# One-hot products of 11, 15 and 17 nodes, and a last LayerNorm with residual in two VectorE operations

**Profiler page.** The page is one execution under the profiler, slowest core; times in us unless marked ns, Lnnn a source line. Parts: engine busy times, 40 slices in busy tenths (PEclk is TensorE's granted clock), DMA queues, the critical chain, the costliest instruction groups (busy, mean ns, idle before and its releaser), DMA issues.

```text
span 831.8 us, 14503 instructions
## 1 busy us (share of the span) xinstructions
PE 740.3 (89%) x4571; PEld 679.4 (82%) x4571; DVE 525.4 (63%) x1186; ACT 437.5 (53%) x916; POOL 540.1 (65%) x535
## 2 busy tenths in 40 slices
PE   1258979998998999899899999989999599999992
PEld 1247969997997999799799989979997499999992
DVE  6486656665665666666566566656642558777872
ACT  5346665555556555655555655565550374544450
POOL 5587777777777677777777777777710146656552
PEclk9999999999999999999999999999999799999996
DMA  8933333333333333333333333333305100000000
GB/s 265 328 115 92 100 101 97 97 99 102 96 96 96 96 96 89 89 97 94 100 96 97 91 95 96 96 89 96 97 26 203 52 2 18 21 25 25 18 20 29
DMA packets 38623, 75.64 MB, mean 91 GB/s; under 512 B 7918, under 2 KB 22782, under 8 KB 38554
## 3 DMA queue, kind: packets, MB, share of 16 engines
q0 software_dynamic: 19968, 54.55, 22.7%
q1 hardware_dynamic: 18074, 19.41, 7.2%
q10 hardware_dynamic: 512, 0.85, 0.4%
HBM read 68.30 MB, written 6.48 MB: 90 GB/s over the span
## 4 chain that ended last, share of the span: by engine, by line
PE 67%; DVE 7%; issue 7%; ACT 6%; POOL 4%; ACTq 3%; DMA 3%; DVEq 1%; SPq 0%; POOLq 0%
PE ps L1185 33%; PE ps L1168 17%; PE ps L1129 5%; PE ps L1131 5%; PE ps L1130 5%; POOL gath L426 3%; DVE lo L832 3%; DMA gath<-xn_d,idx_col 2%; ACTq L584 2%; ACT hi L573 1%; ACTq L579 1%; ACT ring L586 1%; ACT xn L551 1%; DVE ps L842 1%; DMA src_rows<-in_src_dram 1%
## 5 line engine op out<-in xcount | busy, mean ns | idle before, releaser
L426 POOL DMA_INDIRECT gath<-xn_d,idx_col x416 | 435.3, 1046 | 151.4 <-issue 126.6
L1185 PE MATMUL ps<-w,ring 128*128 128x256 f32 (+1 forms) x1600 | 377.7, 387 | 14.2 <-ACT ring L586 14.2
L1185 PEld LDWEIGHTS ps<-w,ring 128*128 128x128 f32 (+1 forms) x1600 | 297.5, 191 | 57.1 <-ACT ring L586 16.2
L832 DVE SCALAR_TENSOR_TENSOR lo<-gath,norm_col,hi 128x256 fp32r<-128x256 f32 x416 | 185.0, 481 | 134.1 <-ACT hi L573 134.1
L1168 PE MATMUL ps<-sel,hi 128*128 128x272 f32 x832 | 197.9, 320 | 33.6 <-DVE lo L832 33.4
L586 ACT ACTIVATE ring<-ps 128x896 f32 (+1 forms) x139 | 129.8, 934 | 185.1 <-DVE ps L842 184.7
L573 ACT ACTIVATE hi<-gath,norm_col 128x256 fp32r<-128x256 f32 x416 | 181.2, 502 | 17.8 <-DMA gath<-xn_d,idx_col 17.8
L1168 PEld LDWEIGHTS ps<-sel,hi 128*128 128x128 f32 x832 | 139.4, 193 | 44.3 <-issue 37.7
L1168 PE MATMUL ps<-sel,lo 128*128 128x272 f32 x832 | 175.1, 292 | 0.0
L826 DVE TENSOR_TENSOR sel<-iota,key_win 128x816 fp32r<-128x816 f32 (+1 forms) x139 | 139.0, 1000 | 0.0
L1168 PEld LDWEIGHTS ps<-sel,lo 128*128 128x128 f32 x832 | 133.0, 192 | 0.0
(11 more groups left out here) (154 smaller groups left out, 564.9 us busy)
## 6 DMA issues: line engine op xcount, KB each, us to landing
gath<-xn_d,idx_col POOLq DMA_INDIRECT x416, 2.8
w<-in_L_gnn_weight_dram SPq DMA_DIRECT2D x16, 256.0 KB, 5.9
w_all<-in_L_ffn_W_dram SPq DMA_DIRECT2D x8, 512.0 KB, 7.8
out_dram<-o SPq DMA_DIRECT2D x12, 256.0 KB, 2.2
x<-in_x_dram SPq DMA_DIRECT2D x2, 640.0 KB, 7.9
xn_d<-xn SPq DMA_DIRECT2D x2, 640.0 KB, 3.3
w_raw<-in_L_ffn_W_dram SPq DMA_DIRECT2D x2, 512.0 KB, 4.1
x<-in_x_dram SPq DMA_DIRECT2D x1, 768.0 KB, 8.2
```

The costliest lines, as they stand in the source:

```text
L426: nc.gpsimd.indirect_dma_start(out=gath[:, slot, :], out_offset=None, in_=xn_d, in_offset=bass.IndirectOffsetOnAxis(ap=idx_flat[:, j:j + 1 ...
L832: V.scalar_tensor_tensor(out=lo[:, j % (2 * GT), :], in0=gath[:, j % (4 * GT), :], scalar=norm_flat[:, j:j + 1], in1=hi[:, j % (2 * GT), : ...
L1185: done = mm(bank[4 + t % 2][0:n, 0:D], agg[:, h, r, col:col + n], w[:, r, h, :], start=k == 0, stop=k == UNITS - 1)
```

**Old kernel.**

| | before |
|---|---|
| median of 3 runs | 830.08 us (830.01 to 832.11) |
| the profiled execution's own time | 833.62 us |
| its span in the profile | 831.8 us |
| granted TensorE clock, mean | 0.974 |
| busy: PE, PE weight load | 740.3 us (89%), 679.4 us (82%) |
| busy: DVE, ACT, POOL | 525.4 us (63%), 437.5 us (53%), 540.1 us (65%) |
| the gathers (L426), 416 of them | 435.3 us busy on POOL |
| one-hot products (L1168), 832 of hi and 832 of lo | 197.9 and 175.1 us busy on PE |
| transform passes (L1185), 1600 | 377.7 us busy on PE |

**Task.**

```python
def gnn(h, weight, norm, src, dst, rel_type):
    transformed = jnp.einsum('ni,rio->rno', h, weight)      # 16 relations, 256 x 256
    msg = transformed[rel_type, src] * norm
    return segment_sum(msg, dst, num_segments=h.shape[0])

def ffn(x, Wr, br, W1, b1, W2, b2, gamma, beta):            # 8 experts, d_ff 512, top 2
    logits = jnp.mean(x, axis=1) @ Wr + br                  # one routing for the whole sequence
...
    h = gelu(jnp.einsum('nd,edf->enf', xf, W1) + b1[:, None, :])
    y = jnp.einsum('enf,efd->end', h, W2) + b2[:, None, :]
    out = jnp.einsum('ne,end->nd', w_dense, y).reshape(B, S, D)
    return layer_norm(out + x, gamma, beta)

x = x + gnn(layernorm(x), L0_gnn_weight, edge_weight1, src, dst, edge_type_16)
x = x + ffn(layernorm(x)[None], L0_ffn_Wr, ...)[0]
```

**Patch.** One-hot products write 11, 15 and 17 nodes (176, 240 and 272 columns) in place of 17 each, at places 0, 5 and 11 in place of 0, 4 and 11; the whole window stays 28 nodes, and the equality test still makes 272 columns for each tile. The last LayerNorm was: VectorE subtract and multiply by the reciprocal root, then GpSimd times gamma, plus beta, plus x. It becomes: GpSimd adds beta to x in place ahead of it, and VectorE does (z - mean) * gamma and then * rstd + (x + beta). ScalarE copies the high part of w2 after the Gelus of the first group in place of ahead of the Gelu table load. The order of the last two groups' stores becomes the plain one.

```diff
--- before.py
+++ after.py
@@ -35,11 +35,11 @@
 
 
 
-WIN = 17
-WK = WIN * N_RELS
-PLACE = (0, 4, 11)
-GN = PLACE[-1] + WIN
-GN_LAST = PLACE[1] + WIN
+WINS = (11, 15, 17)
+PLACE = (0, 5, 11)
+WK = max(WINS) * N_RELS
+GN = PLACE[-1] + WINS[-1]
+GN_LAST = PLACE[1] + WINS[1]
 
 
 
@@ -294,8 +294,8 @@
         ffn1_done, gelu_done, ghi_ready, glo_ready = sem("ffn1_done"), sem("gelu_done"), sem("ghi_ready"), sem("glo_ready")
         ffn2_done, xlb_ready, z_ready, stat3_ready, mv3_ready = (
             sem("ffn2_done"), sem("xlb_ready"), sem("z_ready"), sem("stat3_ready"), sem("mv3_ready"))
-        rstd3_ready, zn_ready, o_ready = sem("rstd3_ready"), sem("zn_ready"), sem("o_ready")
-        fin_step, o_by_dve = sem("fin_step"), sem("o_by_dve")
+        rstd3_ready, zg_ready, xb_ready, o_ready = (
+            sem("rstd3_ready"), sem("zg_ready"), sem("xb_ready"), sem("o_ready"))
         out_written = [sem("out_written0"), sem("out_written1")]
 
         HALVES = (slice(0, D_FF // 2), slice(D_FF // 2, D_FF))
@@ -359,12 +359,7 @@
                 sp.dma_start(b2_pair[0:1, k, :], b2_in[bass.ds(e, 1), :]).then_inc(b2_got, 16)
 
             def store_out(gi, b, full_group):
-                if isinstance(gi, int) and gi == NG - 2:
-                    sp.wait_ge(o_by_dve, 3)
-                elif isinstance(gi, int) and gi == NG - 1:
-                    sp.wait_ge(o_ready, NG - 1)
-                else:
-                    sp.wait_ge(o_ready, gi + 1)
+                sp.wait_ge(o_ready, gi + 1)
                 if full_group:
                     sp.dma_start(out[bass.ds(gi * TG, TG), :].rearrange("(s p) d -> p s d", p=P),
                                  o[:, b, :, :]).then_inc(out_written[b], 16)
@@ -470,19 +465,10 @@
                 rstd_pool(mv3[:, b, 0:n, 1], rstd3[:, bass.ds(gi * 2, n)], n, minus_half[:, 0:n],
                           rstd3_ready, step_at)
 
-            def finish(gi, b, n):
-
-                pool.wait_ge(zn_ready, gi + 1)
-                if not isinstance(gi, int) or gi >= 2:
-                    pool.wait_ge(out_written[b], gi * 8 - (8 * b))
-                zb, ob = z[:, b, 0:n, :], o[:, b, 0:n, :]
-                bc = lambda a: a[:].unsqueeze(1).to_broadcast([P, n, D])
-                done = 2 * (NG - 2) if isinstance(gi, int) and gi == NG - 1 else gi * 2
-                nc.gpsimd.tensor_tensor(ob, zb, bc(gamma), ALU.mult).then_inc(fin_step, 1)
-                pool.wait_ge(fin_step, done + 1)
-                nc.gpsimd.tensor_tensor(ob, ob, bc(beta), ALU.add).then_inc(fin_step, 1)
-                pool.wait_ge(fin_step, done + 2)
-                nc.gpsimd.tensor_tensor(ob, ob, x[:, bass.ds(gi * 2, n), :], ALU.add).then_inc(o_ready, 1)
+            def add_beta(gi, n):
+                cols = x[:, bass.ds(gi * 2, n), :]
+                nc.gpsimd.tensor_tensor(cols, cols, beta[:].unsqueeze(1).to_broadcast([P, n, D]), ALU.add
+                                        ).then_inc(xb_ready, 1)
 
             pool.wait_ge(xlt_ready, KH * NT + KH)
             nc.gpsimd.tensor_copy(xs_hi[:, 0, :, :], acc[:, :, 0:TG]).then_inc(xshi_ready, 1)
@@ -498,7 +484,7 @@
             add_b2(0, 2)
             base_steps = steps[0]
 
-            def step(gi, b, first=False):
+            def step(gi, b):
 
                 if not isinstance(gi, int) or gi + 2 < NG:
                     pool.wait_ge(ffn1_done, gi * NU + NU)
@@ -506,19 +492,18 @@
                                           ).then_inc(xshi_ready, 1)
                 if not isinstance(gi, int) or gi + 1 < NG:
                     add_b2(gi + 1, 1 if isinstance(gi, int) and gi + 1 == NG - 1 else 2)
-                if not first:
-                    finish(gi - 1, 1 - b, 2)
-                rstd_out(gi, b, 1 if isinstance(gi, int) and gi == NG - 1 else 2, gi + (base_steps + 1))
-
-            step(0, 0, first=True)
+                n = 1 if isinstance(gi, int) and gi == NG - 1 else 2
+                add_beta(gi, n)
+                rstd_out(gi, b, n, gi + (base_steps + 1))
+
+            step(0, 0)
             step(1, 1)
             step(2, 0)
             with pool.Fori(1, 5) as i:
                 step(2 * i + 1, 1)
                 step(2 * i + 2, 0)
             step(11, 1)
-            rstd_out(NG - 1, 0, 1, base_steps + NG)
-            finish(NG - 1, 0, 1)
+            step(12, 0)
 
 
         @block.scalar
@@ -666,15 +651,15 @@
             for k, e in enumerate(chosen):
                 nc.scalar.activation(b1s[:, k * NF:(k + 1) * NF], b1t[:, bass.ds(e * NF, NF)], ACT.Copy
                                      ).then_inc(b1s_ready, 1)
-            for k in range(TOP_K):
+            nc.scalar.activation(warm[:, 1:2], rt[:, 11, 0:1], ACT.Gelu)
+            act.wait_ge(b1s_ready, TOP_K)
+
+            def w2_high(k):
                 act.wait_ge(w2s_ready, k + 1)
                 half = slice(k * NF, k * NF + NF)
                 nc.scalar.activation(w2_hi[:, half, :], w2_raw[:, half, :], ACT.Copy).then_inc(w2hi_ready, 1)
 
-            nc.scalar.activation(warm[:, 1:2], rt[:, 11, 0:1], ACT.Gelu)
-            act.wait_ge(b1s_ready, TOP_K)
-
-            def gelu_group(gi, b):
+            def gelu_group(gi, b, first=False):
                 for u in range(NU):
                     act.wait_ge(ffn1_done, gi * NU + (u + 1))
                     act.wait_ge(glo_ready, gi * NU + (u + 1))
@@ -688,8 +673,10 @@
                         act.wait_ge(ffn2_done, gi * 2)
                     nc.scalar.activation(g_hi[:, b, 2 * u:2 * u + 2, :], g[:, u % 2, :, :], ACT.Copy
                                          ).then_inc(ghi_ready, 1)
-
-            gelu_group(0, 0)
+                    if first and u < TOP_K:
+                        w2_high(u)
+
+            gelu_group(0, 0, first=True)
             gelu_group(1, 1)
             with act.Fori(0, 5) as i:
                 gelu_group(2 * i + 2, 0)
@@ -787,7 +774,12 @@
 
                 a, b = fl[:, 0, :], fl[:, 1, :]
                 after(V.tensor_scalar(a, key_flat, float(N_RELS * N_NODES), None, ALU.is_lt))
-                after(V.scalar_tensor_tensor(out=a, in0=win_flat, scalar=float(WK), in1=a, op0=ALU.is_ge, op1=ALU.mult))
+                for i in range(GT):
+                    V.scalar_tensor_tensor(out=a[:, i:N_TILES:GT], in0=win_flat[:, i:N_TILES:GT],
+                                           scalar=float(N_RELS * WINS[i]), in1=a[:, i:N_TILES:GT], op0=ALU.is_ge,
+                                           op1=ALU.mult).then_inc(dve_meta, 1)
+                meta[0] += GT
+                dve.wait_ge(dve_meta, meta[0])
                 after(V.scalar_tensor_tensor(out=a, in0=win_flat, scalar=0.0, in1=a, op0=ALU.is_lt, op1=ALU.max))
                 n = GT * (NGR - 1)
                 for i in range(GT):
@@ -1073,12 +1065,23 @@
                 last.then_inc(mv3_ready, 1)
 
             def norm_out(gi, b, n):
+
                 dve.wait_ge(rstd3_ready, gi + 1)
+                dve.wait_ge(xb_ready, gi + 1)
                 for s in range(n):
-                    last = V.tensor_scalar(z[:, b, s, :], z[:, b, s, :], mv3[:, b, s, 0:1],
-                                           rstd3[:, bass.ds(gi * 2 + s, 1)], ALU.subtract, ALU.mult)
-                last.then_inc(zn_ready, 1)
-
+                    V.scalar_tensor_tensor(out=z[:, b, s, :], in0=z[:, b, s, :], scalar=mv3[:, b, s, 0:1],
+                                           in1=gamma[:], op0=ALU.subtract, op1=ALU.mult).then_inc(zg_ready, 1)
+                if not isinstance(gi, int) or gi >= 2:
+                    dve.wait_ge(out_written[b], gi * 8 - (8 * b))
+                for s in range(n):
+                    dve.wait_ge(zg_ready, gi * 2 + (s + 1))
+                    last = V.scalar_tensor_tensor(out=o[:, b, s, :], in0=z[:, b, s, :],
+                                                  scalar=rstd3[:, bass.ds(gi * 2 + s, 1)],
+                                                  in1=x[:, bass.ds(gi * 2 + s, 1), :].rearrange("p a d -> p (a d)"),
+                                                  op0=ALU.mult, op1=ALU.add)
+                last.then_inc(o_ready, 1)
+
+            dve.wait_ge(bc_in, 32)
             for u in range(NU):
                 gelu_lo(0, 0, u)
             dve.wait_ge(b2_ps, 1)
@@ -1106,17 +1109,7 @@
             step(11, 1)
             step(12, 0)
 
-            dve.wait_ge(bc_in, 32)
-            dve.wait_ge(zn_ready, NG - 1)
-            dve.wait_ge(out_written[1], 16 * (NG // 2 - 1))
-            both = lambda a: a[:].unsqueeze(1).to_broadcast([P, 2, D])
-            V.tensor_tensor(o[:, 1, :, :], z[:, 1, :, :], both(gamma), ALU.mult).then_inc(o_by_dve, 1)
             norm_out(12, 0, 1)
-            dve.wait_ge(o_by_dve, 1)
-            V.tensor_tensor(o[:, 1, :, :], o[:, 1, :, :], both(beta), ALU.add).then_inc(o_by_dve, 1)
-            dve.wait_ge(o_by_dve, 2)
-            V.tensor_tensor(o[:, 1, :, :], o[:, 1, :, :], x[:, NT - 3:NT - 1, :], ALU.add).then_inc(o_by_dve, 1)
-
 
         @block.tensor
```

(5 more changed lines are left out.)

**Estimate beforehand.** TensorE was taken as the bound, nearly always busy, with GpSimd's gathers close behind and capping the products' gain near 28 us. 830 - 22 (narrower products) - 3 (expert stage) = 805 us, range 798 to 815 us.

**Outcome.** New time over old: 0.9779, so faster.

| | before | after |
|---|---|---|
| median | 830.29 us (830.01 to 832.11, 4 runs) | 813.09 us (811.75 to 814.62, 4 runs) |
| ratio of the times, 95% interval | | 0.9779 (0.9764 to 0.9794) |
| the profiled execution's own time, its span | 833.62 us, 831.8 us | 814.62 us, 812.7 us |
| granted clock, mean of the profiled execution | 0.974 | 0.967 |
| last gather issued (start) | 606.3 us | 596.9 us |

The kernel is 17.2 us faster by the medians. The two profiled executions lie 19.1 us apart, and that is what the positions in the table split up: 11.5 us are won by the first expert product, 4.8 us between the first and the last expert product, and 2.7 us behind the last one (of these 1.6 us up to the last store's issue).

A forecast was written before the change was run, and what follows sets the result against it.

The forecast's parts named there:

- the narrower products: One-hot products on TensorE: up to the last gather's lag, narrowing to 176, 240 and 272 columns was taken to save 22 us.
- the rest: Expert stage: first Gelu wait gone, last store about 1 us earlier, TensorE staying the bound; together 3 us.
- cost by the column: One-hot products: 0.46 ns for each column, so 512 fewer columns save 0.235 us a group at most, about 30 us.
- a fixed part in a short product: One-hot products: if short ones keep a fixed part, the gain is nearer 22 us than about 30 us.
- GpSimd follows closely: Gathers take 4.04 us a group with 16.1 us of buffer waits, so GpSimd caps the gain near 28 us.
- the first groups give nothing: Start of the gather stage: the first groups are bound by gathers anyway, one reason for taking 22 us.
- the first Gelu: Expert stage: TensorE's 0.9 us wait for it goes, since the Gelu table now loads before the w2 copies.
- The tail: End of kernel: last store about 1 us earlier, two VectorE operations standing for three on GpSimd.
- VectorE without GpSimd beside it: Expert stage: VectorE gains 1.2 us of work per group but loses GpSimd's company; TensorE stays the bound.
- The other side: Slower case, chance 0.02: a missed edge gives over 2000 us; or gathers already the whole bound, slower VectorE tails, 833 us.
- general path: Runs if the narrower windows miss an edge of this input; time then exceeds 2000 us, an estimate.

**Why the prediction was right in its range and wrong in its terms.**

The forecast was 805 us, 25 us less, with 798 to 815 us as range; the measured 813.09 us is faster, inside the range and near its upper end, with two thirds of the forecast gain. Two terms were off, in opposite directions: the narrower products were put at 22 us and gave 10 to 11.5 us, the rest was put at 3 us and gave about 8 us. With the first term as measured and the second as forecast the sum would be 815.5 to 817 us, outside the range, so that the total fell inside it was luck.

**The main cause of the gain** is the shorter one-hot products. A full group of the edge walk repeats every 3.99 us in place of 4.10 us on TensorE, which is busy nearly all the time in this stage: 100 groups behind the 20th took 408.9 us and take 397.4 us, the 18 others, at which TensorE waits, 88.5 us in both. The first expert product starts 11.5 us earlier (660.7 to 649.1 us). The narrower products alone made the kernel before 10.3 us faster (822.40 against 832.66 us).

**The step that failed: cost by the column.** The prediction took 0.46 ns for each column, from pairs of 272 columns 0.25 us apart, and with it 30 us at most (139 x 0.235 is 32.7 us) and 22 us as its term. Measured were 11.5 us, 0.11 us a full group in place of 0.235 us. Products of 240 columns do follow that rule (240 x 0.46 = 110 ns, measured mostly 110 to 113 ns). Those of 176 columns don't: 111 to 113 ns in place of 81 ns. With products of 128, 128 and 192 columns (the edges beyond them left out of the sums) every pair still took 0.22 to 0.23 us, so some 112 ns is a floor for a product of any smaller width. With only 64 weight columns loaded for the lo products (the low part of the other 64 features left out), the gap behind these at 176 columns fell to 81 ns. The floor is the weight load: each product brings one of 128 columns, loads run beside products, and below about 240 streamed columns their pace is the slower one. The records of the loads show it, in medians: with 272 columns a load starts 3 ns behind the start of the product ahead of its own, with 176 columns 30 ns and with 128 columns 52 ns behind it, but 110 to 112 ns behind the load before it, and behind a load of 64 columns again 3 ns behind the product. Three quarters of the narrowing (96 of 128 columns over the three tiles) was in the tile that ran into this floor. The prediction had allowed for a fixed part in a short product, and put it much too small.

The Trainium skill, page "TensorE: Matmul & The Clock Gate", section "LDWEIGHTS (loading the stationary operand)", gives a load as its columns divided by 1.2, so 107 ns for 128 columns and 53 ns for 64, whatever the number of rows. By that rule the trace agrees: loads of 128 columns start 110 to 112 ns apart, and with 64 columns the gap is the 81 ns that 176 streamed columns cost by themselves. Its section "Back-to-back issue gap" states about 81 ns a matmul as sustained for 128 streamed columns; here products of float32r data with 128 columns stood at 112 ns, and the measurement decides.

**Right that GpSimd follows closely, wrong on how much it would allow.** The forecast was that the gathers, at 4.04 us a group, would cap the gain of a faster TensorE near 28 us. After the change they run at 4.06 us a group against 4.12 us for the stage, with 5.2 us of waiting for buffers in place of 16.1 us, so they are not what held the gain. With products narrower still (128, 128 and 192 columns, the edges beyond them left out) a full group repeats every 3.93 us, the first expert product comes another 5.6 us earlier (643.5 us), and TensorE waits for split tiles hardly more (5.1 us in place of 4.2 us between 125 and 605 us). But its last one-hot product starts 7.7 us behind the start of the last gather, in place of 15.2 us; in the first groups, which wait for gathers, it is 4.8 to 5.0 us at the least, so about 3 us are left. By that one run the cap is near 17 + 3 = 20 us, an estimate, and not near 28 us; a gain of 22 us from the products could not have arrived in full.

**Right: the first groups give nothing.** The sixth group starts at 60.7 us before and 60.8 us after, the 21st at 125.2 and 125.3 us; all of the stage's gain comes behind it, 11.5 us over 118 groups, 0.10 us each on average.

**Right: the first Gelu and the tail, the tail too small.** TensorE's wait of 0.9 us for the first Gelu is gone. The tail was put at 1 us and gave 2.7 us: 1.6 us from the last expert product to the last group's store, and 1.1 us behind the issue. Of the latter it is only argued that the large store of the group before, issued 3.1 us ahead of the last ones in place of 1.4 us, is out of their way. All kernels here with 3.1 us between these stores end 7.8 us behind the last issue and both with 1.4 us end 8.9 us behind it, but no run changed the stores alone.

**Missed: VectorE without GpSimd beside it.** The prediction said that VectorE gains 1.2 us of work a group and loses GpSimd's company, and left both out of the sum because TensorE was the bound in this stage. TensorE was that only to 98% or so (153.1 of 155.0 us busy): at each of eleven boundaries between the second product of one group and the first product of the next it started late, by 3.8 us in all, 0.06 to 0.15 us behind the end of VectorE's xs_lo. Ten of thirteen xs_lo took 1.78 us, beside GpSimd's operations; at the first boundary xs_lo was short and started late. After the change xs_lo takes 0.68 us, ends 1.0 us or more ahead of TensorE's need, and the boundaries cost nothing. VectorE's LayerNorm gained 20.6 us in 13 groups, 1.6 us each, and its xs_lo and g_lo gave back 28.5 us. With two GpSimd operations a group put back into a scratch tile, VectorE's (z - mean) * gamma rose from 0.79 to 1.45 us and g_lo from 1.00 to 1.16 us, both ahead of xs_lo in its order; TensorE waited for xs_lo at all eleven boundaries, the lateness rose to 9.2 us and the kernel took 825.15 us, 0.9930 of the kernel before on the same chip, where the whole change stands at 0.9779. The whole of LayerNorm, stores and w2 copies was worth 8.0 us (with the old one-hot windows put back into the kernel after, it took 824.67 against 832.66 us), where the prediction had 3 us. No run separated these three from each other.

The Trainium skill, page "SBUF — State Buffer", section "SBUF: two separate sides", says that a VectorE operation with two SBUF inputs and a GpSimd operation that reads SBUF hold a port pair exclusively, so that the later one waits for the whole of the other. The trace bears it out for xs_lo: 0.68 us in the kernel after, 1.78 us where it started at 751.95 us beside a GpSimd operation that ended at 753.17 us, 0.56 us ahead of its own end.

**The clock.** The granted clock of the profiled executions was 0.974 before and 0.967 after, but the other three runs of after had 0.977 and 0.978, and in the profiled executions with either part of the change alone it was 0.968, as in all runs of before beside them. Among the four runs of after, 0.967 goes with 814.62 us and 0.977 to 0.978 with 811.75 to 813.21 us, so it is worth two us or so, and it explains neither the gain nor what is missing of it.

**The other side.** The prediction's general path, which would have run if an edge had fallen outside its window, did not run; no run has a number for the 2000 us that it was given.

**What to carry to other kernels.**

Before narrowing a matmul, look for two widths of it in the trace, or run one: below some width the weight loads set the pace, here about 112 ns for 128 float32r columns, reached at 240 streamed columns, and making a product narrower than that gains nothing. If an engine is busy to 98%, the missing two per cent still have a cause that can be read from the distances between starts at the joints of its loop. Moving elementwise work from GpSimd to VectorE can make VectorE's total smaller, when its operations with two inputs had been waiting for GpSimd's.

**What the runs showed of the hardware beyond what was expected.**

A product of 128 streamed columns takes as long as one of 192 when both load 128 float32r weight columns (111 to 113 ns), and a product of 176 columns that loads only 64 weight columns is followed after 81 ns. The gap behind a short product is that of its own weight load, not of its successor's: loads of 128 columns start 110 to 112 ns apart, even where the product ahead started 30 or 52 ns before. Two GpSimd operations of 128x512 a group, which nobody reads (a ratio to before of 0.9930 in place of 0.9779), cost about 12 us in 13 groups; in the profiled execution 9.2 us of it are TensorE's late starts, behind VectorE operations that became longer and stand ahead of the one that TensorE waits for.
